# Two-layer graph attention: high and low parts of an operand side by side in one TensorE product

## What was changed

The high and low parts of the graph operand lie next to each other, as those of the values already do. For three of four row tiles one product of 130 columns yields both parts' sums, each in its own 65 columns of PSUM; the fourth row tile keeps two products of 65 columns into the same place, since four times 130 columns do not fit in one bank. The rests `plo` of the attention weights keep products of 65 columns. ScalarE copies 455 columns in place of 260 for each sum, and GpSimd adds the two parts in two new instructions a slot.

```diff
@@ preparation: the layout of the graph layer's operand
-            uws = sb(prep, "uws", [P, 2, H, 2, 2 * UW], F16)
+            uws = sb(prep, "uws", [P, 2, H, 2, 2, 2, F1], F16)
...
-                        act.activation(uws[:, t // 2 % 2, :, t % 2, 0:UW], tw[:, t % 2].rearrange("p h k f -> p h (k f)"), ACT.Copy).then_inc(uw_hi, 1)
+                        act.activation(uws[:, t // 2 % 2, :, t % 2, :, 0, :], tw[:, t % 2], ACT.Copy).then_inc(uw_hi, 1)
...
-                                uws[:, t // 2 % 2, :, t % 2, UW : 2 * UW], tw[:, t % 2].rearrange("p h k f -> p h (k f)"),
-                                uws[:, t // 2 % 2, :, t % 2, 0:UW], ALU.subtract,
+                                uws[:, t // 2 % 2, :, t % 2, :, 1, :], tw[:, t % 2],
+                                uws[:, t // 2 % 2, :, t % 2, :, 0, :], ALU.subtract,
@@ main stage: buffers and PSUM
-            HB = SUB * F1
+            HW = (2 * SUB - 1) * F1
...
-            wallU = sb(main, "wallU", [P, 2, SUB, F1], F32)
-            wallO = sb(main, "wallO", [P, SUB, F1], F32)
+            wallU = sb(main, "wallU", [P, 2, SUB, 2 * F1], F32)
+            wallO = sb(main, "wallO", [P, SUB, 2 * F1], F32)
...
-            psO = ps_all[:, 4, 0:HB].rearrange("p (s c) -> p s c", s=SUB)
-            psU = [ps_all[:, 5 + k, 0:HB].rearrange("p (s c) -> p s c", s=SUB) for k in range(2)]
+            psO = ps_all[:, 4, :]
+            psU = [ps_all[:, 5 + k, :] for k in range(2)]
...
+            def passes(r):
+
+                return ((2 * F1, 0),) if r < SUB - 1 else ((F1, 0), (F1, F1))
@@ gat_sums (GpSimd)
+                        nc.gpsimd.tensor_tensor(
+                            wallU[:, :, 0 : SUB - 1, 0:F1], wallU[:, :, 0 : SUB - 1, 0:F1], wallU[:, :, 0 : SUB - 1, F1 : 2 * F1], ALU.add
+                        ).then_inc(u_folded, 1)
+                        hold(u_folded, g + 1)
                         for k, to in ((0, num), (1, num2)):
                             nc.gpsimd.tensor_tensor(
-                                to[:], wallU[:, k], fac[:, k, :, h : h + 1].to_broadcast([P, SUB, F1]), ALU.mult
+                                to[:], wallU[:, k, :, 0:F1], fac[:, k, :, h : h + 1].to_broadcast([P, SUB, F1]), ALU.mult
                             ).then_inc(num_chain, 1)
@@ att_add (GpSimd)
+                        hold(att_sums_out, a + 1)
+                        nc.gpsimd.tensor_tensor(
+                            wallO[:, 0 : SUB - 1, 0:F], wallO[:, 0 : SUB - 1, 0:F], wallO[:, 0 : SUB - 1, F1 : F1 + F], ALU.add
+                        ).then_inc(o_folded, 1)
+                        hold(o_folded, a + 1)
                         hold(rdo_ready, a + 1)
@@ gather (TensorE)
-                                    for half in range(2):
-                                        col = half * UW + k * F1
+                                    for width, col in passes(r):
                                         last = nc.tensor.matmul(
-                                            psU[k][:, r, :], masks[:, p % MASKS, at], uw[:, 2 * p + t, col : col + F1],
-                                            start=(p == 0 and t == 0 and r == 0 and half == 0), stop=(p == PAIRS - 1), skip_group_check=True,
+                                            psU[k][:, r * 2 * F1 : r * 2 * F1 + width], masks[:, p % MASKS, at],
+                                            uw[:, 2 * p + t, k * 2 * F1 + col : k * 2 * F1 + col + width],
+                                            start=(p == 0 and t == 0 and r == 0), stop=(p == PAIRS - 1), skip_group_check=True,
                                         )
@@ weigh (TensorE)
-                                for n, (w, half) in enumerate(((Ehi[:, g % RING, at], 0), (Ehi[:, g % RING, at], 1), (plo[:, g % RING, at], 0))):
-                                    last = nc.tensor.matmul(
-                                        psO[:, r, :], w, vs[:, jt, half * F1 : (half + 1) * F1],
-                                        start=(jt == 0 and r == 0 and n == 0), stop=(jt == NT - 1), skip_group_check=True,
+                                for width, col in passes(r):
+                                    nc.tensor.matmul(
+                                        psO[:, r * 2 * F1 : r * 2 * F1 + width], Ehi[:, g % RING, at], vs[:, jt, col : col + width],
+                                        start=(jt == 0 and r == 0), stop=(jt == NT - 1), skip_group_check=True,
                                     )
+                                last = nc.tensor.matmul(
+                                    psO[:, r * 2 * F1 : r * 2 * F1 + F1], plo[:, g % RING, at], vs[:, jt, 0:F1],
+                                    start=False, stop=(jt == NT - 1), skip_group_check=True,
+                                )
@@ sums, att_sums (ScalarE)
-                        act.activation(wallU[:].rearrange("p k s c -> p k (s c)"), ps_all[:, 5:7, 0:HB], ACT.Copy).then_inc(sums_out, 1)
+                        act.activation(wallU[:].rearrange("p k s c -> p k (s c)")[:, :, 0:HW], ps_all[:, 5:7, 0:HW], ACT.Copy).then_inc(sums_out, 1)
...
-                        act.activation(wallO[:], psO, ACT.Copy).then_inc(att_sums_out, 1)
+                        act.activation(wallO[:].rearrange("p s c -> p (s c)")[:, 0:HW], psO[:, 0:HW], ACT.Copy).then_inc(att_sums_out, 1)
```

More of the change, by code:

```diff
@@ L276, in _ @@
                         sp.dma_start(
-                            uw_d[:, :, 2 * j : 2 * j + 2, :].rearrange("h p t c -> p h t c"), uws[:, j % 2]
+                            uw_d[:, :, 2 * j : 2 * j + 2, :].rearrange("h p t c -> p h t c"), uws[:, j % 2].rearrange("p h t k i f -> p h t (k i f)")
                         ).then_inc(uw_out[j % 2], 16)
@@ L631, in bass_gat_then_masked_attention @@
             fac_ready = sem(main, "fac_ready")
+            o_folded = sem(main, "o_folded")
+            u_folded = sem(main, "u_folded")
             num_chain = sem(main, "num_chain")
```

## What the kernel has to compute

```python
# layer 0, per head
hp = h @ W                                    # 4096 x 64
e = leaky_relu(f_src[:, None] + f_dst[None, :], 0.2)
att = softmax(where(adj > 0, e, -9e15))
x = layernorm(x + elu(att @ hp))
# layer 1, per head
scores = where(adj > 0, (q * SCALE) @ k.T, -9e15)
x = layernorm(x + softmax(scores) @ v)
```

## Baseline

| | before |
|---|---|
| median of 3 executions | 3404.5 us (3402.89 to 3405.41) |
| profiled execution, its time / its span | 3400.9 us / 3399.1 us |
| TensorE busy (products) | 3174.5 us, 93% |
| VectorE busy | 2809.2 us, 83% |
| ScalarE busy | 2741.8 us, 81% |
| GpSimd busy | 1473.1 us, 43% |
| products on TensorE | 65409 |

### One profiled run, no edit

The page is one execution under the profiler, slowest core; times in us unless marked ns, Lnnn a source line. Parts: engine busy times, 40 slices in busy tenths (PEclk is TensorE's granted clock), DMA queues, the critical chain, the costliest instruction groups (busy, mean ns, idle before and its releaser), DMA issues.

```text
span 3399.1 us, 146297 instructions
## 1 busy us (share of the span) xinstructions
PE 3174.5 (93%) x65409; PEld 2409.1 (71%) x65409; DVE 2809.2 (83%) x3063; ACT 2741.8 (81%) x3655; POOL 1473.1 (43%) x982
## 2 busy tenths in 40 slices
PE   7957779999999999999999999999999999999998
PEld 4456667777777777777777777777777777776665
DVE  5567678888988898888988888888988888788877
ACT  4467878889888888889888888889888888886564
POOL 5578963444444444444434443444434332233000
PEclk8978989999999999999999999999999999999999
DMA  6589964444544454444544454444544434323221
GB/s 218 176 255 261 280 215 139 134 145 132 176 143 135 148 157 151 140 140 142 168 143 132 150 154 151 142 139 145 164 143 133 137 123 127 96 84 95 80 70 49
DMA packets 311284, 502.33 MB, mean 148 GB/s; under 512 B 28792, under 2 KB 167544, under 8 KB 310648
## 3 DMA queue, kind: packets, MB, share of 16 engines
q1 hardware_dynamic: 310656, 492.96, 47.3%
HBM read 424.67 MB, written 68.19 MB: 145 GB/s over the span
## 4 chain that ended last, share of the span: by engine, by line
PE 62%; ACT 12%; DVE 10%; issue 6%; DMA 2%; POOL 1%; SPq 1%; DVEq 0%; POOLq 0%; ACTq 0%
PE ps_all L1066 18%; PE ps_all L1084 17%; PE ps_all L1048 11%; PE ps_all L1050 8%; ACT steps L1128 7%; PE ps_all L1029 5%; ACT E L1139 4%; DVE plo L1257 4%; DVE E L1248 2%; PE ps_all L1047 2%; DVE mpos L1233 2%; PE ps_all L1000 1%; DMA E<-in_L_gnn_x_dram 1%; PE ps_all L1012 1%; ACT qq L1176 1%
## 5 line engine op out<-in xcount | busy, mean ns | idle before, releaser
L1139 ACT ACTIVATE E<-ps_all,shift 128x1024 f32<-128x1024 f32 x1024 | 1138.5, 1112 | 400.8 <-PE ps_all L1050 360.5
L1128 ACT ACTIVATE steps<-src_bc,dst_up 128x512 fp8e4<-128x512 f32 x2048 | 1347.4, 712 | 12.1 <-DMA src_bc<-src_scratch 12.1
L1257 DVE TENSOR_TENSOR plo<-E 128x1024 f16<-128x1024 f32 x1024 | 1307.4, 1294 | 53.4 <-ACT E L1139 44.4
L1084 PE MATMUL ps_all<-vs,E 128*128 128x65 f16 x16384 | 894.5, 194 | 47.3 <-DVE plo L1257 44.9
L1084 PEld LDWEIGHTS ps_all<-vs,E 128*128 128x128 bf16 x16384 | 805.8, 97 | 97.0 <-DVE plo L1257 46.6
L1084 PE MATMUL ps_all<-vs,plo 128*128 128x65 f16 x8192 | 860.4, 192 | 0.0
L1066 PEld LDWEIGHTS ps_all<-uw,mpos 128*128 128x128 fp8e4 x16384 | 635.1, 98 | 297.8 <-issue 74.4
L1084 PEld LDWEIGHTS ps_all<-vs,plo 128*128 128x128 f16 x8192 | 765.2, 99 | 0.7 <-issue 0.6
L1066 PE MATMUL ps_all<-uw,mpos 128*128 128x65 f16 x16384 | 674.6, 194 | 87.5 <-DVE mpos L1233 83.3
L1048 PE MATMUL ps_all<-qT,kT 128*128 128x512 f16 x2048 | 744.7, 381 | 0.0
L1233 DVE TENSOR_TENSOR mpos<-steps,adjT 128x512 int32<-128x512 int32 x512 | 431.3, 842 | 370.9 <-issue 260.7
(11 more groups left out here) (116 smaller groups left out, 2283.8 us busy)
## 6 DMA issues: line engine op xcount, KB each, us to landing
uw<-uw_scratch SPq DMA_DIRECT2D x256, 520.0 KB, 3.8
vs<-v_scratch SPq DMA_DIRECT2D x256, 260.0 KB, 3.9
kT<-kT_scratch SPq DMA_DIRECT2D x256, 256.0 KB, 3.2
adj_s<-in_adj_dram SPq DMA_DIRECT2D x112, 512.0 KB, 5.2
uw_scratch<-uws SPq DMA_DIRECT2D x16, 1040.0 KB, 4.7
src_bc<-src_scratch SPq DMA_DIRECT2D x64, 256.0 KB, 4.3
adjT_scratch<-strip SPq DMA_DIRECT2D x112, 128.0 KB, 4.2
adjT<-adjT_scratch SPq DMA_DIRECT2D x56, 256.0 KB, 4.3
```

What stands on the lines that cost most here:

```text
L1084: last = nc.tensor.matmul(psO[:, r, :], w, vs[:, jt, half * F1 : (half + 1) * F1], start=(jt == 0 and r == 0 and n == 0), stop=(jt == NT - ...
L1128: last = act.activation(steps[:, p % MASKS, t, :], src_bc[:, s.i, :], ACT.Relu, bias=dst_up[:, jt, s.gh : s.gh + 1], scale=STEP_UP, satura ...
L1139: act.activation(E[:, g % RING, :], psS[g % 2], ACT.Exp, bias=shift[:, s.ab % 2, s.ah : s.ah + 1], scale=SCALE).then_inc(e_ready, 1)
L1257: nc.vector.tensor_tensor(plo[:, g % RING, :], E[:, g % RING, :], Ehi[:, g % RING, :], ALU.subtract).then_inc(plo_done, 1)
```

## On the chip

Run time went up by 0.55%.

The changed kernel takes 3424.6 us (median of 4, 3421.5 to 3426.5), beside 3405.0 us for the kernel before: a ratio of 1.0055, 95% interval 1.0042 to 1.0068. It became slower by about 20 us. The two profiled executions, 3400.9 and 3421.5 us, had nearly the same mean granted clock of TensorE, 0.982 and 0.983, so the clock is not the reason.

What follows compares the result with a forecast made beforehand. TensorE was taken to set the pace where graph and attention slots overlap. Gains of 50 and 3 us less 8 for longer copies gave 45 us less: 3360 us, 8 in 10 between 3335 and 3392.

Steps and rivals of the forecast that it cites:

- TensorE sets the pace of the overlapped slots, and a product costs 3.5 ns beside its columns: Slots with graph and attention: TensorE busy 387.16 of 400 us; 18 products fewer a step save 1.0 us a slot.
- 92% of that, 50 us, reaches the end: 54 slots with both layers: of 54 us saved on products, the 92% on TensorE's chain of waits shortens the kernel.
- the 3 us forecast: Ten attention-only slots: 6 products fewer in each of 16 steps, 3.5 ns each, save 3 us.
- The longer copies of ScalarE cost 8 us: ScalarE's copies of graph and attention sums: about 0.6 us longer a slot together, mostly in slack, so 8 us.
- GpSimd's adds fit into the time in which it waits for VectorE's reciprocals, and so cost nothing: Adds of perhaps 2 us before `num` and 1 before `ao` fit into GpSimd's wait of 4.2 us a slot.
- The strongest way to the other side: GpSimd's longer chain, contending, holds VectorE at its reciprocal over 1 us a slot, TensorE behind it: 3425 us; slower 0.06.

## Afterwards

### Why the prediction was wrong

The prediction was a gain of 45 us, to 3360; measured was a loss of about 20 us, to 3424.6. The main cause: GpSimd's two new adds a slot slow down VectorE's instructions beside them, VectorE delivers the attention weights' rest `plo` late, and TensorE waits for it. With the adds taken out of the changed kernel (the low parts' sums of three row tiles are then missing from the result) it took 3367.3 us, and with the adds alone put into the kernel before it took 3448.3 us in place of 3406.7. So the adds cost 57 us in the one and 42 us in the other, and the 39 us that the kernel gains without them are more than spent.

- **TensorE sets the pace of the overlapped slots, and a product costs 3.5 ns beside its columns: right.** A gather step fell from 0.97 to 0.93 us with 12 products fewer, 3.3 ns each. Without the adds a plain slot (no change of block) fell from 46.29 to 45.32 us, by 0.97 us where 1.0 was forecast, and TensorE's work in the 54 slots with both layers fell by 52.4 us, beside 54.
- **92% of that, 50 us, reaches the end: too high.** Without the adds these 54 slots fell from 2562.8 to 2531.9 us, by 31 us. TensorE, with less to do, stood idle for 87.2 us in place of 65.6: its waits for `plo` rose from 39.6 to 47.5 us and those for ScalarE's exponentials from 24.7 to 36.4. The share was read from a kernel with a slower TensorE. The slots at a change of block gained less than the plain ones; the ten slots of attention alone gave the 3 us forecast (332.8 to 329.8 us).
- **The longer copies of ScalarE cost 8 us: too high.** With copies as short as before, adds kept, the time was 3422.2 us, within the spread of the changed kernel.
- **GpSimd's adds fit into the time in which it waits for VectorE's reciprocals, and so cost nothing: this step failed, by 57 us.** They do fit there as far as GpSimd's own order goes; they were even shorter than forecast (1.27 and 0.94 us, where 2 and 1 were put), and in a plain slot of the changed kernel, 1032.70 to 1079.18 us, VectorE came to the reciprocal 2.75 us after its input was ready. The step took an add on a half-idle engine as free and left out what it does to the engine beside it. VectorE's two kinds of mask, `plo` and the masked exponentials took 90.6 us longer in all, with the same instructions: in that slot the mask `mneg`, 0.69 us undisturbed, took 1.27 us beside a GpSimd addition that lay elsewhere in the kernel before. Between 1600 and 2000 us VectorE was 89% full (355.71 of 400 us), so a few lengthened instructions in a row used up its slack, and in that slot TensorE stood idle for 0.81 us until `plo` was there. Over the 54 slots its waits for `plo` were 47.5 us without the adds and 71.1 us with them.
- **The strongest way to the other side was a contention that holds VectorE at its reciprocal, at 3425 us: the right engine pair, but another place.** VectorE waited there for 6.7 us in the whole trace; it is its masks, `plo` and `E` that are drawn out. That the time came out almost exactly is luck: it set a loss of 65 us (3425 - 3360) against a gain of 45, where the adds cost 57 and the gain without them was 39; both were too high, and the errors cancel.

That the delay comes from what the adds do beside VectorE, and not only from their length, was shown by write-only fills of at least the same duration in their place: 3383.4 us. VectorE's four groups fell from 2612 to 2525 us, and no instruction with only a fill beside it was longer than with no neighbour at all. About 41 of the 57 us come back with the fills. The cause of the other 16 is open: the execution profiled with fills also had a lower granted clock (0.977 beside 0.982 without the adds). How far each single add contributes was not tried.

The Trainium skill, page "SBUF — State Buffer", section "Who interferes with whom", states that a VectorE instruction with two inputs in SBUF contends with a GpSimd instruction that reads SBUF, "not with one that only writes it". The runs agree: VectorE's masking of the exponentials (`E`) took 1.91 us beside an add and the multiplication behind it, and 1.22 beside a fill.

### What to carry to other kernels

An addition on GpSimd is not free because GpSimd has idle time: look at which VectorE instructions will run beside it, compare their durations in the trace with and without a GpSimd neighbour (here 0.69 us for a mask without, and 1.27 us for one beside an addition), and ask whether VectorE has the slack in that stretch, not on the mean of the kernel. A GpSimd instruction that only writes is the cheaper neighbour: with fills in place of the adds 41 of 57 us came back. When TensorE is made faster, the engine that feeds it has less slack just then, so count both together: without the adds, 52 us less work on TensorE made the overlapped slots only 31 us shorter. Merging products of 65 columns did pay here, 3.3 ns for each one that went; it is the adding of the two parts that needs another place, and none was tried.

### What the runs showed of the hardware

- Weight loads of 128 columns were hidden behind products of 65 columns: 32 products, each with its own load, took 0.97 us, 30.3 ns each, and a product of 512 columns 215 ns. From these two I estimate that a product costs only about 3.4 ns beside its columns; taking 12 of the 32 away, loads included, while keeping the columns saved 0.04 us.
- With no GpSimd instruction beside it, a VectorE mask (128 x 512, int32) never took more than 0.70 us and a `plo` or `E` (128 x 1024) never more than 1.23. Everything longer ran beside GpSimd, 272 us in the kernel before already. What another order of GpSimd's work would give back of these was not tried.
- The slowing goes both ways: the same GpSimd instruction, the sum into `XA` (256 columns), took 0.72 us at the least; in one plain slot of each kernel it took 0.96 us beside the two masks in the kernel before and 1.49 us beside `plo` and `E` in the changed one.
- A GpSimd instruction also moves those behind it: in a plain slot the add of 0.97 us before `ao` brought `ao`, `XA` and `G` beside other VectorE instructions than before.
